# Weights of two MLPs rounded in other stages, a reordered phase memory, and products of zeros in an attention body

**Profile.** How to read it: one execution, slowest core, us unless ns; L and a number is a source line. 1 busy time by engine, 2 the same in 40 slices (tenths; PEclk the granted TensorE clock), 3 DMA queues, 4 the chain that set the end, 5 groups by cost and what they waited for, 6 DMA issues and landing times. The chain is left out here.

```text
span 501.1 us, 7019 instructions; the slowest of 8 cores (484.1 to 501.1 us)
## 1 busy us (share of the span) xinstructions
PE 437.4 (87%) x2450; PEld 273.1 (54%) x2450; DVE 322.7 (64%) x616; ACT 270.1 (54%) x443; POOL 164.8 (33%) x148
## 2 busy tenths in 40 slices
PE   5796999988999979996999999999768887848787
PEld 2484568644444346873556556443346665525586
DVE  4887469548996056862777574631368897674566
ACT  3665555532588655563457464566355645415455
POOL 3138267540000015762000000000247887350265
PEclk9898899999999999998999565589989999877999
DMA  7900063010000005702000000000546330200043
GB/s 172 314 14 1 0 165 91 4 40 0 1 1 2 1 1 107 148 0 101 0 1 3 0 1 1 1 0 1 205 159 164 107 103 0 70 1 0 11 121 72
DMA packets 13827, 27.36 MB, mean 55 GB/s; under 512 B 1840, under 2 KB 4664, under 8 KB 13664
## 3 DMA queue, kind: packets, MB, share of 16 engines
q1 hardware_dynamic: 13792, 26.91, 19.0%
HBM read 26.69 MB, written 0.22 MB: 54 GB/s over the span
## 5 line engine op out<-in xcount | busy, mean ns | idle before, releaser
L555 POOL TENSOR_TENSOR hl<-hw,hh 128x512 fp32r<-128x512 f32 (+1 forms) x76 | 102.9, 1374 | 51.8 <-ACT hh L457 51.8
L1418 DVE TENSOR_REDUCE peak<-ps 128x1 f32<-128x512 f32 (+3 forms) x152 | 94.5, 676 | 33.1 <-PE ps L1136 32.7
L1328 ACT ACTIVATE probs<-ps 128x1024 f32<-128x1024 f32 (+1 forms) x76 | 76.4, 1012 | 22.2 <-PE ps L1175 21.3
L289 POOL TENSOR_TENSOR w_lo<-raw_weights,w_hi 128x768 fp32r<-128x768 f32 x13 | 25.7, 1995 | 140.0 <-DVE w_hi L281 121.7
L457 ACT ACTIVATE hh<-hw 128x512 fp32r<-128x512 f32 (+1 forms) x80 | 45.7, 571 | 42.6 <-DVE hw L520 41.4
L520 DVE TENSOR_TENSOR hw<-hw,row_ring 128x512 f32<-128x512 f32 (+1 forms) x60 | 57.7, 961 | 6.6 <-DMA row_ring<-expert_rows 4.5
L1199 PE MATMUL ps<-probs,spread 128*32 128x256 f32 (+2 forms) x640 | 57.0, 442 | 1.3 <-ACT probs L1328 1.1
L508 DVE TENSOR_TENSOR hw<-sg,u_ps 128x512 f32<-128x512 f32 (+1 forms) x80 | 48.3, 608 | 11.8 <-PE u_ps L391 7.6
L437 ACT ACTIVATE sg<-g_ps 128x512 f32<-128x512 f32 (+1 forms) x80 | 42.3, 531 | 19.1 <-PE g_ps L391 18.5
L1136 PE MATMUL ps<-keys,queries 32*128 32x512 f32 (+3 forms) x192 | 50.0, 489 | 2.4 <-DVE peak L1418 2.1
L1175 PE MATMUL ps<-queries,keys 32*128 32x512 f32 (+3 forms) x192 | 43.5, 488 | 0.0
(11 more groups left out here) (299 smaller groups left out, 775.8 us busy)
## 6 DMA issues: line engine op xcount, KB each, us to landing
row_ring<-expert_rows SPq DMA_DIRECT2D x37, 256.0 KB, 4.3
raw_weights<-in_mlp SPq DMA_DIRECT2D x20, 384.0 KB, 8.2
row_ring<-expert_rows SPq DMA_DIRECT2D x17, 128.0 KB, 4.1
mats_levels<-in_mats_levels SPq DMA_DIRECT2D x1, 1216.0 KB, 6.5
mats_mixing<-in_mats_mixing SPq DMA_DIRECT2D x1, 832.0 KB, 5.1
mats_first<-in_mats_first SPq DMA_DIRECT2D x1, 768.0 KB, 7.0
row_ring<-expert_rows SPq DMA_DIRECT2D x3, 192.0 KB, 3.0
picked_bf<-in_picks SPq DMA_DIRECT2D x1, 512.0 KB, 11.7
```

Of the source, the lines that this page charges most:

```text
L555: pool.tensor_tensor(hl[:, slot, :], hw[:, slot, :], hh[:, slot, :].bitcast(F32), ALU.subtract).then_inc(sig("h_lo").sem, 1)
L1328: act.activation(probs[0:tile, step % RINGS, :, 0:used], ps[0:tile, at:at + 2, 0:used], ACT.Exp, scale=SOFTMAX_SCALE).then_inc(sig("probs" ...
L1418: dve.tensor_reduce(to, of, AX.X, ALU.max).then_inc(sig("peak_found").sem, 1)
```

**Old kernel.**

| | us |
|---|---|
| median of 3 runs | 507.27 |
| lowest and highest | 505.54, 512.12 |
| profiled execution, its own time | 502.88 |
| its span on core 6, the slowest | 501.1 |
| its span on core 0, on core 4 | 484.7, 484.1 |
| PE, DVE, ACT, POOL busy on core 6 | 437.4, 322.7, 270.1, 164.8 |
| mean granted TensorE clock, core 0, core 6 | 0.950, 0.918 |

**Reference program.**

```python
def phase_memory(x):                        # first block
    magnitude = sigmoid(x @ W_mag.T + b_mag) * 5.0
    phi = random_phases * position * 0.01
    mem_r, mem_i = cumsum(magnitude * x * cos(phi)), cumsum(magnitude * x * sin(phi))
    mr, mi = mem_r / sqrt(cumsum(magnitude) + 1e-8), mem_i / sqrt(cumsum(magnitude) + 1e-8)
    phi_q = phi + x @ W_q.T + b_q
    context = concatenate([x * cos(phi), x * sin(phi),
                           mr * cos(phi_q) + mi * sin(phi_q), mi * cos(phi_q) - mr * sin(phi_q)])
    h = layernorm(context) * ln_g + ln_b
    return x + gelu(h @ W1.T + b1) @ W2.T + b2

def levels(query):                          # fifth block
    for lvl in range(4):
        outs.append(multi_head_attention(query[:, ::2 ** lvl], in_proj[lvl], out[lvl]))
    current = outs[-1]
    for lvl in (2, 1, 0):
        current = upsample(current) @ up_w[lvl].T + up_b[lvl] + outs[lvl]
    return current

x = x + phase_memory(norm(x))
x = x + mlp0(norm(x))                       # 16 experts of 128 units, top 4, and 256 shared units
x = x + attention0(norm(x))                 # 16 heads, rotary embedding
x = x + mlp0(norm(x))                       # the same weights again
x = x + levels(norm(x))
x = x + mlp1(norm(x))                       # 8 experts of 352 units, top 2
x = x + time_and_channel_mix(norm(x))
x = x + mlp1(norm(x))                       # the same weights again
```

**Modification.**

- Of mlp0's nine pieces, two high parts and two remainders move into the layer norm ahead of the first MLP, three remainders into that MLP (GpSimd), and VectorE takes four remainders between its two normalisations of the phase memory. ScalarE rounds one piece before its sigmoids.
- mlp1's eleven pieces are brought and rounded by GpSimd during the levels' attention, through a buffer of two pieces, so that `mlp1` starts with rounded weights.
- The phase memory multiplies x by the waves before it weighs them, and takes the squares of the first two quarters of the context as one square of x.
- The blanks and ones of the spread tiles are set at other places: the largest in the starting stage, the others in the first attention and in the layer norm ahead of the levels.
- Some tiles of the attention share memory. In the levels, each half block up to the sixteenth gets a product of zeros, 128x512 in bf16, added to the context bank.

```diff
...
@@ -227,7 +227,8 @@
...
 FIRST = 1
-LATEST = 3
+ROUNDING = 2
+LATEST, EARLIEST = 2, 6
...
@@ -264,7 +265,7 @@
...
     def low_by_dve(self, n):
...
-        return n >= self.pieces - LATEST if self.early else n >= EARLY and n % 2 == 1
+        return n < EARLIEST if self.early else n >= EARLY and n % 2 == 1
...
@@ -292,6 +293,33 @@
...
+    def bring(self, sp, rows):
+        sp.dma_start(self.rows[:, :], rows).then_inc(self.k.count_of("rows_in").sem, 16)
+        for n in range(self.pieces):
+            if n >= ROUNDING:
+                low = self.k.count_of("weights_low")
+                sp.wait_ge(low.sem, low.at(n - ROUNDING + 1))
+            sp.dma_start(self.raw[:, n % ROUNDING, :], self.source[:, self.part(n)]).then_inc(self.k.count_of(f"weights_in_{n}").sem, 16)
+        rows_in = self.k.count_of("rows_in")
+        sp.wait_ge(rows_in.sem, rows_in.at(1))
+    def split(self, pool):
+        high, low = self.k.count_of("weights_high"), self.k.count_of("weights_low")
+        for n in range(self.pieces):
+            self.arrived(pool, n)
+            raw, part = self.raw[:, n % ROUNDING, :], self.part(n)
+            pool.tensor_copy(self.hi[:, part], raw).then_inc(high.sem, 1)
+            pool.wait_ge(high.sem, high.at(n + 1))
+            pool.tensor_tensor(self.lo[:, part], raw, self.hi[:, part].bitcast(F32), ALU.subtract).then_inc(low.sem, 1)
+    def is_split(self):
+        for n in range(self.pieces):
+            self.k.count_of(f"weights_in_{n}").advance(1)
+        self.k.count_of("weights_high").advance(self.pieces)
+        self.k.count_of("weights_low").advance(self.pieces)
+        self.k.count_of("rows_in").advance(1)
+        self.whole = True
     def parts(self, tile):
...
@@ -301,6 +329,12 @@
...
             self.round_high(dve, n)
+    def rest_in_norm(self, dve):
+        for n in range(self.pieces - LATEST, self.pieces):
+            self.round_high(dve, n)
+        for n in range(4, EARLIEST):
+            self.take_rest(dve, n)
...
@@ -328,7 +362,8 @@
...
     w_hi, w_lo, rows, tiles = weights.hi, weights.lo, weights.rows, weights.tiles
-    cutting = not weights.whole
+    cutting = not weights.whole and not weights.early
+    left = list(range(EARLIEST, weights.pieces)) if weights.early and not weights.whole else []
     logits = routing[:, 0:blocks * experts].rearrange("p (t n) -> p t n", n=experts)
...
@@ -370,7 +405,7 @@
...
                     bank = j % 2
-                    if cutting:
+                    if cutting or j // 2 in left:
                         weights.wait_rest(pe, j // 2)
...
@@ -556,6 +591,8 @@
...
                         weights.take_rest(pool, piece)
+                    if j in range(1, 2 * len(left), 2):
+                        weights.take_rest(pool, left[j // 2])
...
@@ -622,13 +659,12 @@
...
-    def offsets(self, pool, between):
+    def offsets(self, pool):
...
         last.then_inc(sig("gains_spread").sem, 1)
-        between()
         pool.wait_ge(sig("phase_reduced").sem, sig("phase_reduced").at(1))
...
@@ -676,6 +712,11 @@
...
                     k.keep_warm(pe, ps[:, 5, :], 8)
+                    pe.wait_ge(sig("sigmoids").sem, sig("sigmoids").at(1))
+                    pe.wait_ge(sig("angle_reduced").sem, sig("angle_reduced").at(1))
+                    pe.wait_ge(sig("squared").sem, sig("squared").at(1))
+                    for b, cols in enumerate(CHUNKS):
+                        pe.matmul(var_ps[b], k.mean_of_4[:, :], squares[:, 0, cols], start=True, stop=False)
                     pe.wait_ge(sig("weights_centred").sem, sig("weights_centred").at(1))
...
@@ -683,17 +724,13 @@
...
                             hidden_products(f, b)
-                    for n, f in enumerate((1, 0)):
-                        pe.wait_ge(sig("squared").sem, sig("squared").at(n + 1))
-                        for b, cols in enumerate(CHUNKS):
-                            pe.matmul(var_ps[b], k.mean_of_4[:, :], squares[:, f, cols], start=(n == 0), stop=False)
                     for b, cols in enumerate(CHUNKS):
...
                         for f in (2, 3):
-                            pe.wait_ge(sig("squared").sem, sig("squared").at(b * 2 + f + 1))
+                            pe.wait_ge(sig("squared").sem, sig("squared").at(b * 2 + f))
                             pe.matmul(var_ps[b], k.mean_of_4[:, :], squares[:, f, cols], start=False, stop=False)
...
@@ -715,6 +752,8 @@
...
                     self.phase_sizes(act)
+                    act.activation(squares[:, 0, :], x[:, :], ACT.Square).then_inc(sig("squared").sem, 1)
+                    weights.round_high(act, 0)
                     act.wait_ge(sig("magnitude_product").sem, sig("magnitude_product").at(1))
...
@@ -733,10 +772,7 @@
...
                         act.activation(self.inv[:, cols], self.inv[:, cols], ACT.Exp, scale=-0.5, bias=k.log_magnitude[:, 0:1]).then_inc(sig("rstd").sem, 1)
-                    for n, f in enumerate((1, 0)):
-                        act.wait_ge(sig("waved").sem, sig("waved").at(n + 1))
-                        square(f, slice(0, S))
-                    for n in range(3):
+                    for n in range(1, 4):
                         weights.round_high(act, n)
...
@@ -744,20 +780,17 @@
...
                         act.activation(mean_squares[:, cols], mean_ps[b], ACT.Square).then_inc(sig("mean_squared").sem, 1)
-                        for n in range(3, 5) if b == 0 else ():
-                            weights.round_high(act, n)
-                    for b, cols in enumerate(CHUNKS):
+                        weights.round_high(act, 4 + b)
                         act.wait_ge(sig("variance").sem, sig("variance").at(b + 1))
...
                         act.activation(rs[:, cols], rs[:, cols], ACT.Exp, scale=-0.5).then_inc(sig("rstd").sem, 1)
-                        if b == 0:
-                            weights.round_high(act, 5)
                     act.preload_act_table(ACT.Gelu)
...
                             act.activation(hidden[:, g, cols], normed[:, g, cols], ACT.Gelu, bias=self.bias[:, g:g + 1]).then_inc(sig("gelus").sem, 1)
+                    weights.round_high(act, 6)
                     ln_exp_table(nc, act)
...
@@ -776,14 +809,13 @@
...
-                    dve.wait_ge(sig("sines").sem, sig("sines").at(2))
+                    for n, wave in enumerate((sin, cos)):
+                        dve.wait_ge(sig("sines").sem, sig("sines").at(n + 2))
+                        dve.tensor_tensor(context[:, 1 - n, :], x[:, :], wave, ALU.mult).then_inc(sig("waved").sem, 1)
                     chain.after(weighed)
...
                     dve.tensor_tensor_scan(self.inv[:, :], self.ones[:, :], self.rate[:, :], 0.0, ALU.mult, ALU.add).then_inc(sig("magnitude_sum").sem, 1)
-                    dve.wait_ge(sig("sines").sem, sig("sines").at(3))
                     wr_made = chain.mark(dve.tensor_tensor(wr, weighted, cos, ALU.mult))
-                    for n, wave in enumerate((sin, cos)):
-                        dve.tensor_tensor(context[:, 1 - n, :], x[:, :], wave, ALU.mult).then_inc(sig("waved").sem, 1)
                     chain.after(wi_made)
...
@@ -813,32 +845,22 @@
...
                     added = chain.mark(dve.tensor_tensor(k.X[:, :], k.X[:, :], x[:, :], ALU.add))
-                    weights.round_high(dve, 6)
-                    weights.take_rest(dve, 6)
                     for b, cols in enumerate(CHUNKS):
...
                             dve.tensor_tensor(normed[:, g, cols], h_ps(b, g), rs[:, cols], ALU.mult).then_inc(sig("hidden_normed").sem, 1)
-                    for n in (7, 8):
-                        weights.round_high(dve, n)
-                    weights.take_rest(dve, 7)
+                        for n in (2 * b, 2 * b + 1):
+                            weights.take_rest(dve, n)
                     chain.after(added)
...
-                @block.gpsimd
-                def _(pool):
-                    pool.wait_ge(sig("retrieved").sem, sig("retrieved").at(4))
-                    for n in range(weights.pieces - LATEST):
-                        weights.take_rest(pool, n)
                 block.sync(arrivals)
             for name, n in (("magnitude_product", 1), ("angle_product", 1), ("bias_product", 1), ("waved", 2), ("retrieved", 4), ("context_mean", NC), ("biased", 1),
-                            ("hidden_product", NC), ("squared", 6), ("mean_squared", NC), ("variance", NC), ("gelus", 2 * NC), ("mlp_out", NC),
+                            ("hidden_product", NC), ("squared", 5), ("mean_squared", NC), ("variance", NC), ("gelus", 2 * NC), ("mlp_out", NC),
                             ("sigmoids", 1), ("sines", 6), ("angle_reduced", 1), ("magnitude_sum", 1), ("logs", 2 * NC), ("rstd", 2 * NC), ("hidden_normed", 2 * NC),
...
@@ -942,25 +964,27 @@
...
-def attention_blanks(k, pool, spread):
-    for s in spread:
-        pool.memset(s[:, :, :], 0.0)
-def attention_fills(k, pool, spread, picked):
+def spread_blank(pool, s):
```

(92 more changed lines are left out.)

**Estimate beforehand.** The limit was taken to differ by stage: VectorE's chain in the phase memory, half clock on the slowest core in the levels' body. 507.3 - 7 + 1 - 12 + 3 - 6 + 2 = 488 us; predicted 487, range 475 to 498.

**Outcome.** Change in run time: -5.9%.

The changed kernel takes 475.87 us (474.33 to 481.73, 4 runs) beside 506.4 us of the kernel before (502.41 to 512.12, 4 runs): a ratio of 0.9412, 95% interval 0.9322 to 0.9501. The profiled execution took 474.52 us, its slowest core 4 has a span of 472.7 us, the fastest, core 5, one of 462.6 us; before, the spans went from 484.1 to 501.1 us. Medians and ranges are here of all executions of a kernel, ratios of its fast ones alone, since some executions fall into a slower state whatever the kernel.

What follows compares the result with a forecast made beforehand.

Steps and rivals of the forecast that it cites:

- The term of the clock in the levels: Levels' body: products of zeros may keep TensorE's clock up; 6 us of gain taken over all likely cases.
- The first mlp1, forecast 12 us: First MLP of layer 1: faster tiles 8 us, routing chain without its GpSimd wait 2.7 us, layer norm 1.3 us.
- The phase memory, forecast 7 us: Phase memory, VectorE the longest chain: 1.7 us for the memset, 3 us tail, 2.5 us shorter chain to second variance.
- The memset that was moved: Phase memory: GpSimd's memset, beside which VectorE's clamp of phi took 3.49 us, leaves this stage; 1.7 us gained.
- The tail, from the second normalisation to the next layer norm: End of the phase memory: a weight remainder held VectorE to 46.36 us before X is added; 3 us gained.
- The way to the second normalisation: Phase memory: four products and two squares fewer shorten the chain to the second variance; 2.5 us gained.
- The levels, forecast a net gain of 1 us: Levels: 6 us gained by the clock, 3 us lost to products of zeros, 2 us to GpSimd's rounding delaying VectorE.
- What the zeros cost, forecast 3 us: Levels' body: 32 products of zeros cost 7 us if nothing hides them; mostly hidden at full clock, 3 us taken.
- That VectorE sets the pace at full clock: Levels' body: at full clock VectorE is the limit and hides most of the zeros' 7 us, leaving 3 us.
- What GpSimd's rounding costs the levels, forecast 2 us: Levels: GpSimd's rounding delays VectorE's small splits of peaks; 2 us lost.
- The first mlp0, forecast a loss of 1 us: First MLP: three pieces of weight rounding go to GpSimd and may return 1 us of the gain.
- The rival of the prediction: Levels: GpSimd's 22 roundings delay reductions, zeros add 0.86 us to each of 16 half-clock blocks; 505 us; within 2% 0.11.

**Why the prediction was right, and which of its terms were off.**

The prediction was 487 us (its terms add up to 488) with a range of 475 to 498; the chip gave 475.87 us, a gain of 30 us where 20 were forecast. That is inside the range by 0.9 us, and two of the four executions (474.33 and 474.52 us) lie under it, so that the range held was in part luck. The direction and the terms of the first mlp1 and the phase memory held. The term of the clock in the levels was too small.

**The main cause of the measured outcome has three parts:** the first mlp1 starts with its weights already rounded, the levels keep TensorE's clock full with products of zeros, and VectorE's work in the phase memory is shorter and stands in a better order. Between the slowest cores, 501.1 and 472.7 us, the first mlp1 gives 11.8 us, the levels 8.4 us and the phase memory 7.2 us of the 28.4. The first two were tested by runs; the phase memory's share is read from the traces alone.

- *The first mlp1, forecast 12 us: measured 11.8 (70.5 to 58.7 us).* With the rounding of these weights put back into this stage, and nothing else of the change taken back, it took 72.1 us in the mean. The parts were right as well. From the layer norm's first product to the first cast of the MLP it took 6.40 us and takes 5.09; eleven transfers were issued there. From that cast to the first gated product it took 7.44 us and takes 4.76, for VectorE's small operations no longer stand behind GpSimd's remainders (a 128x32 cast 1.71 us, now 0.18). From there to the end, where six output products in 5 us became eight, it took 56.7 us and takes 48.8. The section "SBUF: two separate sides" of the Trainium skill's page SBUF — State Buffer calls the ports that VectorE and GpSimd share an exclusive lock, held for a whole instruction; the trace of the phase memory agrees: the same remainder of a piece takes VectorE 0.91 us alone and took 2.55 us where GpSimd was still at a remainder until 1.73 us after its start.
- *The phase memory, forecast 7 us: measured 7.2 (39.5 to 32.3 us), but by other shares.* The memset that was moved was to give 1.7 us and gave 0.3: VectorE was ready early, but SyncE issued transfers until 14.97 us, and the stage ended with those. The tail, from the second normalisation to the next layer norm, shrank by 3.5 us (8.15 to 4.61), forecast 3: no weight remainder stands any longer between the last product and the adding of X. The way to the second normalisation shrank by 3.3 us beyond the 0.3, forecast 2.5. The total is right by luck: two terms too small covered one too large.
- *The levels, forecast a net gain of 1 us (6 by the clock, less 3 for the zeros and 2 for GpSimd's rounding): measured 8.4 us between the slowest cores (128.4 to 120.0 us).* This is the step that failed. In the kernel before, TensorE had half clock (1.2 instead of 2.4 GHz) in the body on five of eight cores, down to a mean of 0.54 over 50 us, and a core without it needed 107.7 us. Up to 20.7 us hung on it, and since the slowest of eight cores is timed, the loss of one core counts in full. The prediction had read that the core with full clock ended its levels 18 us earlier, and took a third of it, 6 us, over all likely cases. What the clock gave is 8.4 us and the costs below, 3.8 and 0.6 us, so 12.8 us between the slowest cores. The runs: with the zeros taken out of the changed kernel half clock came back on six cores and it took 484.25 us (0.9665 of the kernel before, against 0.9412 with them); with the zeros as the only change the kernel before had full clock in the body on all cores and took 0.9899 of its time. That is a gain of 5 us, where the two ratios with and without zeros make it 13 us (7 to 19) in the changed kernel. Why the zeros are worth more there is open; in the traces the kernel with the zeros alone still lost the clock ahead of the body, on two cores for 17 us.
- *What the zeros cost, forecast 3 us: 3.8 us* (107.7 to 111.5 us on cores with full clock all through the stage, the kernel before against the same with the zeros alone). Eight such products in a row take 1.89 us, so 32 would take 7.6 us if nothing hid them; half was hidden, not most. That VectorE sets the pace at full clock was not in the rows: on core 0 before TensorE was busy for 15.00 of 15 us there and VectorE for 12.81. *What GpSimd's rounding costs the levels, forecast 2 us: 0.6 us* (111.9 us on the fastest core of the changed kernel, 111.3 us with the rounding moved back to mlp1). VectorE's long work there are the maxima of scores in PSUM (128x512): while GpSimd rounded one took 682 ns, else 681 (medians over the eight cores).
- *The first mlp0, forecast a loss of 1 us: 2.5 us on cores with full clock (48.8 to 51.3 us), yet none in the mean (51.4 to 51.3).* TensorE waited 2.6 us for GpSimd's low parts on the slowest core where it had waited 0.6. What made up for it: in the kernel before TensorE idled 4.4 us ahead of that layer norm and had half clock after it (0.62 over 7.9 us on that core), as had four others. In the changed kernel it idled 0.8 us there, and no core had half clock in this stage. That the shorter tail of the phase memory did this is read from the traces; no run tested it. Two cores had a clock of 0.81 in this stage before; without them the mean went from 50.7 to 51.3 us.

The rival of the prediction, that GpSimd's roundings hold up the reductions and the zeros lengthen every block at half clock, had one true half. The reductions weren't held up (682 against 681 ns). But where the clock was lost in spite of zeros, with products of 32 rows and 32 columns, half blocks took 2.27 us for 1.74, a block 1.06 us more rather than the 0.86 us of the rival, and the kernel 505.17 us. With products of 128 rows and columns the clock didn't fall in the body on any core, in one profiled execution of each of three kernels.

What is left: on the two slowest cores of the changed kernel, with 120.0 and 119.8 us for the levels, the half clock now comes in the filling of that stage, ahead of the body, where no zeros stand. GpSimd rounds there, but it isn't that: without any rounding in the levels one core (119.9 us) lost the clock at the same place, and with the zeros alone two did (118.4 and 120.0 us). The window of core 4 (TensorE busy 16.87 of 17 us, clock 0.64):

```profile
245.00:262.00 17.00, 16.87 (x56) 9.70 (x55) 10.16 (x17) 6.23 (x11) 14.63 (x11) 0.64 0.43 134
```

Six of the eight cores took 111.9 to 114.1 us, so 6 to 8 us of this execution's time still hang on that. Further products there were not tried.

**What to carry to other kernels.**

Where the slowest of several cores is timed, price a loss of clock by the worst core, not by the mean, and look at the granted clock by core and stage ahead of busy times. In a stage of matmuls that use 32 rows or 32 columns of the array, a product of zeros that uses the whole array can be worth more than its time, but count it at both clocks: here about half of it hid at full clock (3.8 of 7.6 us), and at half clock it was all paid (0.53 us each). Work of GpSimd did no harm beside VectorE's reductions of PSUM tiles (682 against 681 ns). Beside VectorE's operations between tiles in SBUF it held them up: a remainder of 0.91 us took 2.55, a cast of 0.18 us took 1.71, a clamp of 0.43 us took 3.49.

**What the runs showed of the hardware that was not expected.**

- The clock did not follow TensorE's time in use. In the body TensorE was busy for 46.9 to 50.0 of 50 us in all kernels, at clocks from 0.51 to 1.00, and within each kernel the cores that lost the clock were busier than those that kept it. On core 6 before it was busy without a gap, at full clock, until the clock fell at 275.3 us:

```profile
262.00:275.00 13.00, 13.00 (x145) 8.00 (x144) 10.20 (x23) 9.81 (x11) 0.00 (x0) 1.00 0.01 2
```

- The section "What's actually happening" of the Trainium skill's page TensorE: Matmul & The Clock Gate says that a monitor sets the clock by how busy TensorE has been recently. If busy means the time in use, these rows say otherwise. Products of zeros with the same 512 columns and the same type kept full clock on eight cores when they used 128 rows and 128 columns, and on one core when they used 32 and 32. So what told these two kernels apart is how much of the array a product of zeros uses; whether the rows, the columns or both, these runs don't tell.
- Which core loses the clock changes: with the same program cores 0, 2 and 3 of the kernel before kept it in the body and 1, 5 and 6 lost most of it, and in 19 further executions of it six different cores were the slowest at least once, 8 to 39 us behind the fastest.
- In the kernel before cores 2 and 3 had a third value, 0.81, for most of the time from 32 to 190 us, and took 85.9 and 87.1 us for the first attention, the others 78.9 to 80.5. With the zeros alone cores 0 and 1 had 0.81 for most of the time from 451 us on. A window of core 2:

```profile
130.00:140.00 10.00, 10.00 (x55) 4.11 (x53) 8.71 (x17) 3.72 (x5) 0.00 (x0) 0.81 0.01 2
```

No run here shows what set it.
